# A two-layer image kernel: batches without a loop, low parts of the conv operand spread over four blocks, two small products moved

## The diff under test

The batches of the second layer are written out, with no loop on any engine. The matmul for the attention (`wsca`) stands between the low and the high part of block 0's convolution. The product for layer 3's bias (`wbd3`) and its addition stand after the convolution block of their slot, and the addition in a slot after the weights' parts; `w3_ready` counts four steps for each image. VectorE's split is done by halves, one in the first and one in the second slot of a chunk. GpSimd's four pieces go one to each slot, where slot 2 had two and slot 3 none.

```diff
--- before.py
+++ after.py
@@ -331,15 +331,8 @@
 
 
 
-            batch(0, True, False, B > 1)
-            if B > 2:
-                batch(1, True, True, True)
-            if B > 3:
-                with eng.Fori(0, B - 3) as i:
-                    batch(i + 2, True, True, True)
-            if B > 1:
-                batch(B - 1, True, True, False)
-            batch(B, False, True, False)
+            for b in range(B + 1):
+                batch(b, b < B, b > 0, b + 1 < B)
 
 
 
@@ -350,7 +343,7 @@
         LN1_AT = FFN_AT + TAIL - 4
         SPLIT_AT = SLOTS - BLOCKS
         PIECES = ((0, 0, 5), (0, 5, PART_ROWS), (1, 0, 5), (1, 5, PART_ROWS))
-        PIECE_AT = ((0,), (1,), (2, 3), ())
+        PIECE_AT = ((0,), (1,), (2,), (3,))
         CONV_BANKS = (bank[0], bank[1], bank[2], bank[7])
         spare = bank[5]
 
@@ -817,7 +810,7 @@
             by_rank(pe, separable, general)
 
 
-            def conv_block(b, i):
+            def conv_block(b, i, between):
                 c, j = i // BLOCKS, i % BLOCKS
                 slot, q, n = c % 2, b * CHUNKS + c, b * SLOTS + i
                 if j == 0:
@@ -837,6 +830,7 @@
                             nc.tensor.matmul(CONV_BANKS[(i + half) % 4][:, :], w_lo[lanes, t, :],
                                              window(lanes, half, t), start=(t == 0), stop=False,
                                              skip_group_check=True)
+                between()
                 acc = CONV_BANKS[i % 4]
 
                 nc.tensor.matmul(acc[:, :].rearrange("p (r w) -> p r w", w=W)[:, :, 0:W:W - 1],
@@ -896,6 +890,19 @@
                 for i in range(SLOTS):
                     if tail and i == LN2_AT + 2:
                         swap_stats(b - 1)
+                    def between():
+                        if tail and i == 0:
+
+                            pe.wait_ge(gtot_ready, b)
+                            if not (isinstance(b, int) and b == 1):
+                                pe.wait_ge(gate2_ready, (b - 1) * TAIL)
+                            nc.tensor.matmul(spare[:, 4:5], wsca[:, :], gtot[:, :], start=True,
+                                             stop=True).then_inc(sca_done, 1)
+
+                    if conv:
+                        conv_block(b, i, between)
+                    else:
+                        between()
                     if tail and i == LN2_AT + 3:
 
                         pe.wait_ge(ln2_ready, b)
@@ -903,15 +910,6 @@
                             mm = nc.tensor.matmul(spare[:, 8 + o:9 + o], wbd3[:, o, :], ln2ab[:, 1:2],
                                                   start=True, stop=True)
                         mm.then_inc(b3_done, 1)
-                    if conv:
-                        conv_block(b, i)
-                    if tail and i == 0:
-
-                        pe.wait_ge(gtot_ready, b)
-                        if not (isinstance(b, int) and b == 1):
-                            pe.wait_ge(gate2_ready, (b - 1) * TAIL)
-                        nc.tensor.matmul(spare[:, 4:5], wsca[:, :], gtot[:, :], start=True,
-                                         stop=True).then_inc(sca_done, 1)
                     if tail and PW2_AT <= i < LN2_AT:
                         if i == PW2_AT:
                             pe.wait_ge(w2_ready, b)
@@ -922,7 +920,7 @@
                         swap_first(1, EARLY, B)
                     if tail and FFN_AT <= i < FFN_AT + TAIL + 2:
                         if i == FFN_AT:
-                            pe.wait_ge(w3_ready, 3 * b)
+                            pe.wait_ge(w3_ready, 4 * b)
                         ffn_block(b - 1, i - FFN_AT)
 
             each_batch(pe, batch)
@@ -1362,23 +1360,22 @@
                 link(nc.vector.tensor_tensor(ab[:, 1:2], lnt[:, 6:7], col[:, b_:b_ + 1], ALU.add))
                 dve.sem_inc(ln2_ready, 1)
 
-            def split_chunk(b, c):
+            def split_half(b, c, half):
 
                 slot, q = c % 2, b * CHUNKS + c
                 if not (isinstance(b, int) and b == 0 and c < 2):
                     dve.wait_ge(conv_done, (q - 1) * BLOCKS)
-                if c == 0:
+                if c == 0 and half == 0:
 
                     nc.vector.memset(split[:, slot, 0, :].bitcast(F32), 0.0)
-                if c == CHUNKS - 1:
+                if c == CHUNKS - 1 and half == 1:
 
                     nc.vector.memset(split[:, slot, 2 * PART_ROWS - 1, :].bitcast(F32), 0.0)
                 dve.wait_ge(chunk_normed, q + 1)
-                for half in range(2):
-                    lo, hi = part_rows(c, half)
-                    nc.vector.tensor_copy(split[:, slot, half * PART_ROWS + lo:half * PART_ROWS + hi, 1:W + 1],
-                                          rawc[:, slot, half * HALF_ROWS + lo:half * HALF_ROWS + hi, :]
-                                          ).then_inc(split_hi, 1)
+                lo, hi = part_rows(c, half)
+                nc.vector.tensor_copy(split[:, slot, half * PART_ROWS + lo:half * PART_ROWS + hi, 1:W + 1],
+                                      rawc[:, slot, half * HALF_ROWS + lo:half * HALF_ROWS + hi, :]
+                                      ).then_inc(split_hi, 1)
 
             def gate_block(b, i, tail):
                 n = b * SLOTS + i
@@ -1436,7 +1433,8 @@
             coefs_first(0, 0, EARLY)
             use_first(0)
             dve.wait_ge(pads_zeroed, 1)
-            split_chunk(0, 0)
+            for half in range(2):
+                split_half(0, 0, half)
 
             def batch(b, conv, tail, nxt):
                 for i in range(SLOTS):
@@ -1444,8 +1442,8 @@
                         gate_ffn(b - 1, i - FFN_AT - 1)
                     following = (b, i // BLOCKS + 1) if i < SPLIT_AT else (b + 1, 0)
                     if conv and i < SPLIT_AT or nxt and i >= SPLIT_AT:
-                        if i % BLOCKS == 0:
-                            split_chunk(*following)
+                        if i % BLOCKS < 2:
+                            split_half(*following, i % BLOCKS)
                     if tail and i == 0:
                         dve.wait_ge(attn_ready, b)
                         nc.vector.tensor_scalar(wbd2_b[:, :], wbd2[:, :], attn[:, :], None,
@@ -1466,15 +1464,17 @@
                     if tail and i == LN2_AT + 1:
                         norm_coefs(b - 1)
                     if tail and i == LN2_AT + 2:
-                        nc.vector.tensor_scalar(w3_rows_b[:, :], w3_rows[:, :], ln2ab[:, 0:1], None, ALU.mult)
+                        nc.vector.tensor_scalar(w3_rows_b[:, :], w3_rows[:, :], ln2ab[:, 0:1], None,
+                                                ALU.mult).then_inc(w3_ready, 1)
+                        dve.wait_ge(w3_ready, 4 * b - 3)
+                        nc.vector.tensor_copy(w3_part[:, 0, :], w3_rows_b[:, :]).then_inc(w3_ready, 1)
+                        dve.wait_ge(w3_ready, 4 * b - 2)
+                        nc.vector.tensor_tensor(w3_part[:, 1, :], w3_rows_b[:, :], w3_part[:, 0, :],
+                                                ALU.subtract).then_inc(w3_ready, 1)
+                    if tail and i == LN2_AT + 3:
                         dve.wait_ge(b3_done, b)
                         nc.vector.tensor_tensor(bias3[:, :], spare[:, 8:10], col[:, PW3B1:PW3B2 + 1],
                                                 ALU.add).then_inc(w3_ready, 1)
-                        dve.wait_ge(w3_ready, 3 * b - 2)
-                        nc.vector.tensor_copy(w3_part[:, 0, :], w3_rows_b[:, :]).then_inc(w3_ready, 1)
-                        dve.wait_ge(w3_ready, 3 * b - 1)
-                        nc.vector.tensor_tensor(w3_part[:, 1, :], w3_rows_b[:, :], w3_part[:, 0, :],
-                                                ALU.subtract).then_inc(w3_ready, 1)
                     if tail and 0 <= i - FFN_AT - 2 < TAIL:
                         add_ffn(b - 1, i - FFN_AT - 2)
                     if nxt and i == LN1_AT:
```

## The program it belongs to

```python
# x: (16, 64, 128, 128) float32
# layer 0: per image: x + bias, repeat 2x2, 12x12 filter, leaky relu * sqrt(2), 12x12 filter, mean of 2x2
# layer 1:
y = ln2d(x, ln1_w, ln1_b)                 # per image and channel, over H and W
y = pw(y, pw1_w, pw1_b)                   # 64 -> 128 channels
y = dwconv3(y, dw_w, dw_b)                # 3x3 per channel
y = simple_gate(y)                        # y[:, :64] * y[:, 64:]
s = y.mean(axis=(2, 3), keepdims=True)
w = sigmoid(pw(s, sca_w, sca_b))
y = y * w
y = pw(y, pw2_w, pw2_b)
x = x + beta1 * y
y2 = ln2d(x, ln2_w, ln2_b)
y2 = pw(y2, pw3_w, pw3_b)
y2 = simple_gate(y2)
y2 = pw(y2, pw4_w, pw4_b)
return x + beta2 * y2
```

## Where the time went without the edit

| | |
|---|---|
| median of 3 runs | 4270.76 us (4270.22 to 4274.79) |
| profiled execution | 4270.2 us, span 4268.4 us |
| TensorE (PE) busy | 4089.7 us, 96% |
| VectorE (DVE) busy | 2998.0 us, 70% |
| ScalarE (ACT) busy | 2170.3 us, 51% |
| GpSimd (POOL) busy | 1407.0 us, 33% |
| shares of the chain that ended last | PE 87%, DVE 6%, ACT 3%, issue 3%, POOL 1% |
| DMA | 114 GB/s over the span |
| one image in the loop (2924.60 to 3081.40 us) | PE busy 152.69 of 156.80 us, granted clock 1.00 |

### One profiled run, no edit

How to read it: one execution, slowest core, us unless ns; L and a number is a source line. 1 busy time by engine, 2 the same in 40 slices (tenths; PEclk the granted TensorE clock), 3 DMA queues, 4 the chain that set the end, 5 groups by cost and what they waited for, 6 DMA issues and landing times.

```text
span 4268.4 us, 129656 instructions
## 1 busy us (share of the span) xinstructions
PE 4089.7 (96%) x49344; PEld 3153.3 (74%) x49344; DVE 2998.0 (70%) x5336; ACT 2170.3 (51%) x3270; POOL 1407.0 (33%) x1125
## 2 busy tenths in 40 slices
PE   5999999999999997999999999999999999999995
PEld 4999999999999997766666666666666666666662
DVE  7778888888888887566666666666666666666666
ACT  2555555555555553344644644654654554564554
POOL 3111111111111111444443543444443443444441
PEclk7999999999999998999999999999999999999998
DMA  1344444444444443835435535534634534544632
GB/s 42 84 121 124 125 125 125 125 124 125 125 125 125 125 125 98 192 84 129 116 89 134 126 84 122 137 87 109 144 84 115 134 91 108 137 99 98 142 83 69
DMA packets 366300, 486.27 MB, mean 114 GB/s; under 512 B 30048, under 2 KB 292448, under 8 KB 341600
## 3 DMA queue, kind: packets, MB, share of 16 engines
q1 hardware_dynamic: 362928, 484.73, 45.9%
q10 hardware_dynamic: 3248, 0.24, 0.1%
HBM read 350.65 MB, written 134.22 MB: 114 GB/s over the span
## 4 chain that ended last, share of the span: by engine, by line
PE 87%; DVE 6%; ACT 3%; issue 3%; POOL 1%; ACTq 0%; DMA 0%; DVEq 0%; SPq 0%; POOLq 0%
PE bank L853 22%; PE bank L682 19%; PE bank L837 13%; PE bank L674 11%; PE bank L667 8%; PE bank L872 5%; PE bank L890 5%; PE bank L881 4%; DVE gate L1419 1%; PE bank L842 1%; ACT t_gate L1036 1%; DVE split L1379 1%; ACT t_out L1041 1%; DVE t_out L1131 1%; ACT t_gate L1013 1%
## 5 line engine op out<-in xcount | busy, mean ns | idle before, releaser
L853 PE MATMUL bank<-split,w_hi 128*128 128x512 f32 x4608 | 1209.1, 407 | 0.0
L628 POOL TENSOR_TENSOR split<-rawc,split 64x640 fp32r<-64x640 f32 (+1 forms) x512 | 785.4, 1534 | 819.6 <-DVE split L1379 781.1
L853 PEld LDWEIGHTS bank<-split,w_hi 128*128 128x128 f32 x4608 | 833.9, 190 | 189.5 <-issue 19.5
L968 ACT ACTIVATE res<-bank 128x512 f32<-128x512 f32 x1024 | 556.2, 595 | 802.5 <-PE bank L674 802.5
L1390 DVE SCALAR_TENSOR_TENSOR gate<-bank,col_o,t_gate 64x512 f32<-64x512 f32 x512 | 380.7, 744 | 823.7 <-ACT t_gate L1013 765.9
L682 PE MATMUL bank<-t_out,res 128*64 128x68 f32 x24576 | 844.1, 225 | 2.5 <-DVE res L1205 2.5
L674 PE MATMUL bank<-t_out,res 64*128 64x134 f32 x8192 | 835.4, 281 | 3.2 <-DVE res L1187 3.2
L1013 ACT ACTIVATE t_gate<-bank,col_o 64x512 f32<-64x512 f32 x512 | 350.2, 684 | 949.3 <-PE bank L853 944.6
L682 PEld LDWEIGHTS bank<-t_out,res 128*64 128x64 f32 x24576 | 771.3, 137 | 68.3 <-DVE res L1205 2.8
L1187 DVE TENSOR_TENSOR res<-res,bank 128x512 f32<-128x512 f32 x1024 | 658.2, 684 | 197.9 <-ACT res L968 184.1
L674 PEld LDWEIGHTS bank<-t_out,res 64*128 64x128 f32 x8192 | 734.0, 187 | 3.7 <-DVE res L1187 3.6
(11 more groups left out here) (140 smaller groups left out, 3233.9 us busy)
## 6 DMA issues: line engine op xcount, KB each, us to landing
rawc<-l_out SPq DMA_DIRECT2D x192, 576.0 KB, 7.5
res<-in_x SPq DMA_DIRECT2D x256, 256.0 KB, 3.0
l_out<-res SPq DMA_DIRECT2D x256, 256.0 KB, 2.3
stage<-l_out SPq DMA_DIRECT2D x512, 128.0 KB, 2.9
res<-l_out SPq DMA_DIRECT2D x128, 512.0 KB, 6.8
out_y<-t_out SPq DMA_DIRECT2D x256, 256.0 KB, 3.1
rawc<-l_out SPq DMA_DIRECT2D x64, 544.0 KB, 7.2
stage<-in_L_conv_pw_w ACTq DMA_DIRECT2D x4, 32.0 KB, 3.2
```

What stands on the lines that cost most here:

```text
L628: pool.tensor_tensor(low, rawc[lanes, slot, half * HALF_ROWS + lo:half * HALF_ROWS + hi, :], low, ALU.subtract).then_inc(split_done, 1)
L853: mm = nc.tensor.matmul(acc[:, :], w_hi[:, t, :], window(slice(0, P), i % 2, t), start=False, stop=(t == 8), skip_group_check=True)
L968: nc.scalar.activation(z[:, par, c, :, :].rearrange("p m u -> p (m u)"), bank[(1, 5)[par] + c][:, :], ACT.Copy, scale=SLOPE).then_inc(z_sc ...
```

## Expected

TensorE was taken to bound the second layer, busy 152.69 of 156.80 us an image. 13.3 us added, less 1.3 and up to 1.5 saved, leaves 10.5 us for 15 images, 158 us: 4428 us, range 4345 to 4475.

## Measured

Run time went up by 5.9%.

The changed kernel takes 4525.73 us (median of 4 runs, 4524.27 to 4531.24); beside it the kernel before took 4272.77 us (4270.22 to 4278.54). The ratio is 1.0592, 95% interval 1.0574 to 1.0611: slower by 253 us. The prediction had the side right and the size too small: 4428 us, with a range up to 4475.

A forecast was written before the change was run, and what follows sets the result against it.

The forecast's parts named there:

- waits at chunk starts: TensorE, second layer: piece 3 behind x2_lo adds 3.9 us at slots 16, 20 and 24, 1.6 us at 28; 13.3 us an image.
- other idle time: TensorE, each image: 1.3 us saved at the bias product and up to 1.5 us of waits taken in by the stalls.
- the sum of the added time: TensorE, each image: 3 x 3.9 + 1.6 = 13.3 us added, all of it waits at chunk starts.
- the bias product's wait of 1.3 us: TensorE, second layer: the product no longer stands ahead of a convolution block, which ends this wait in each image.
- The two waits ahead of the FFN's products: TensorE, each image: up to 1.5 us of waits taken in by the stalls, such as 0.9 us for GpSimd's part.
- the wait for the weights scaled by the attention: TensorE, block 0: ScalarE's sigmoid still stands behind its work on block 0, so the wait of 1.3 us stays.
- the missing loop takes nothing off TensorE's path: Second layer: removing the loop takes nothing off TensorE's path that the profile shows.

## Looking back

### Why the prediction was right on the side and too low on the size

The main cause of the slower time is the place of one GpSimd instruction. The low part of a chunk is written in four pieces, and the change put the last of them behind the FFN's low part of the fourth slot, which itself waits for ScalarE. TensorE then stands idle at four chunk starts of each of 15 images, 12.2 us an image, and after the three long waits it runs at half clock, which costs another 8 to 9 us. With the pieces at their old slots and all else changed, the kernel took 4216.3 us; with the pieces spread and nothing else changed, 4577.9; the whole change took 4525.7 and the kernel before 4272.8. In an image of the changed kernel, against one before:

| term, for one image | forecast | measured |
|---|---|---|
| waits at chunk starts | +13.3 us | 3.23 + 3.85 + 3.73 + 1.39 = +12.2 us |
| slower matmuls behind them (TensorE busy 161.44, before 152.69) | none | +8.75 us |
| other idle time (before 4.11 us, after 174.07 - 161.44 - 12.20 = 0.43) | -2.8 us | -3.7 us |
| sum | +10.5 us | +17.3 us |
| 15 images | +158 us | +259 us, of a span longer by 260.9 |

- That the last piece would make TensorE wait, at which four chunk starts, and about how long: right, and for the reason given, the order of instructions. In the trace ScalarE normalizes a chunk for 2.31 us, then makes the high part of the FFN's input, GpSimd takes 1.26 us for the low part, and only then does the piece of 1.44 us. The long waits came out at 3.2 to 3.9 us, where I had 3.9 for each, and the short one at 1.39, where I had 1.6.
- The step that failed is the sum of the added time, which held waits and nothing else. It left out that a wait of this length also slows what comes after it. Behind 43 of the 45 waits of 3.2 to 3.9 us 18 products took 4.21 us in place of 2.3, and the granted clock was 0.50 wherever it was read there, that is 1.2 GHz in place of 2.4; the next 9 took about 3.1 in place of 2.37. In the image of the table the `w_lo` products grew by 5.86 us (43.28, before 37.42) and the `w_hi` products by 2.26 (77.96, before 75.70), together 8.1 of the 8.75; the rest is not assigned. The page on TensorE in the Trainium skill, "TensorE: Matmul & The Clock Gate", Part 1, describes these two states, the lower for an engine that has been idle, the higher for a busy one; the trace agrees, with 0.50 and 1.00. That idleness is the cause was shown by a run: with 12 more matmuls laid into each of the three long waits and everything else as changed, the chunks still started when the last piece was there, but the kernel took 4415.0 us, 111 us less, its image 7.7 us less (166.39 us in place of 174.07), and the 18 products took 2.39 us at full clock. Added to my own numbers the term gives 10.5 + 8.75 = 19.25 us an image, 289 us in all or 4560 us; the measured 4525.7 lies under that because the waits were 1.1 us shorter and the saving 0.9 us larger than I had them.
- That the bias product's wait of 1.3 us would go: right for the 15 images. One wait of 3.4 us is left in the whole kernel, at the very end, where the tail of the last image has no convolution beside it (before: 16 waits, 23.6 us, with the same one of 3.4 at the end). The two waits ahead of the FFN's products, 0.9 and 0.5 us, went as well. The prediction had counted them as taken in by the long waits; and with the pieces spread and nothing else changed they do go. But they are gone too with the pieces at their old slots and the rest changed, so the rest of the change ends them as well. Which part of it does was not isolated.
- That the wait for the weights scaled by the attention would stay at 1.3 us: wrong, it fell to 0.43. ScalarE's sigmoid does stay behind its work on block 0, as the prediction said. But VectorE's scaling of the weights, behind the sigmoid, took 0.28 us in place of 1.09. Before, it was drawn out by GpSimd's piece beside it: in one image the piece ended at 3079.79 and the scaling at 3079.87. In the changed kernel VectorE makes only the first half of the split ahead of the scaling, GpSimd does the two pieces of that half (2.97 us) and is done 1.2 us before the scaling begins. In an image of the kernel before that also stands outside the loop, GpSimd did all four pieces in one go (6.47 us), across the scaling, which took 1.25 us. So the split by halves is what clears it, as far as the traces show; no run put it back alone. The page "SBUF — State Buffer" of the Trainium skill, section "SBUF: two separate sides", calls the pair of ports that VectorE and GpSimd share "an exclusive lock, not a bandwidth split"; the ends of the two instructions, 0.08 us apart, agree with that.
- That the missing loop takes nothing off TensorE's path: right within what can be measured. With the loop put back on the kernel with the pieces at their old slots, it took 4218.9 us against 4216.3, with intervals that overlap, and the scaling stayed at 0.29 us. Before that run I held the missing loop for the cause of the shorter scaling; the scaling is as short with the loop.

### What to carry to other kernels

Work that is spread "evenly" over slots of a program is spread only in program order: before moving an instruction behind another, ask what that other one waits for, since the moved one now waits for it too, and whether a third engine needs the moved one earlier. Here GpSimd had time to spare (30% busy), and one piece behind the wrong instruction cost 309 us all the same.

When a change makes TensorE wait for some microseconds, price the matmuls behind the wait too: here they added 8 to 9 us to 12.2 us of waiting in each image. And when a change of several parts comes out slower, try each part by itself: undoing one line turned a loss of 253 us into a gain of 56.

### What was not expected of the hardware

- The clock does not fall by the length of a wait alone. The old wait of 1.34 us for the bias product was followed by slow `w_lo` products (3.91 us in place of 2.38) in 2 of the 15 images of the kernel before, and in all 15 with the pieces spread alone (3.76 to 3.92 us). The waits of 1.35 to 1.41 us at the last of the four chunk starts were all followed by products at full clock, 2.4 us. Nor did every long wait cost the same: with the pieces spread alone, one wait of 3.18 us was followed by 2.40 us at a clock of 1.00 and one of 3.80 us by 3.33 us, the other 43 by 4.21. What tells these apart was not settled.
- A small VectorE instruction (128x128, float32) took 0.28 us with no GpSimd instruction under way, and 1.0 to 1.4 us where one had about 1 us or more still to run when it began (15 images of the kernel before). Such an instruction on TensorE's path is worth a look at what GpSimd does at that moment.
- At the loop's edge VectorE began its next work some 3 us late (3.03 us in the kernel before, 2.92 with the loop put back), and at once where the images were written out. TensorE lost almost nothing by it (0.16 us an image).
